# Nine buffers for x, weighted x of the scan on GpSimd, and gate/up weights rounded by ScalarE's conversion to integers

**Profiler page.** The page is one execution under the profiler, slowest core; times in us unless marked ns, Lnnn a source line. Parts: engine busy times, 40 slices in busy tenths (PEclk is TensorE's granted clock), DMA queues, the critical chain, the costliest instruction groups (busy, mean ns, idle before and its releaser), DMA issues.

```text
span 4521.3 us, 51146 instructions; the slowest of 8 cores (4495.9 to 4521.3 us)
## 1 busy us (share of the span) xinstructions
PE 3923.3 (87%) x17396; PEld 1695.4 (37%) x17396; DVE 2101.4 (46%) x2744; ACT 1232.2 (27%) x1929; POOL 291.6 (6%) x398
## 2 busy tenths in 40 slices
PE   5746999998999999999999779888888885557998
PEld 2313433343444444444444333333333331122443
DVE  2667623534111011011011676666666657669556
ACT  2222212322333343343333111111111113333334
POOL 0121010130000000000000000000000000000000
PEclk8867997799999999999999889999999995789999
DMA  7110331045999999998986028888888880335667
GB/s 148 63 61 21 66 67 28 1 93 132 257 239 236 228 231 223 227 237 220 229 222 182 19 58 144 146 142 147 146 146 144 141 120 33 93 110 150 220 196 237
DMA packets 199116, 656.18 MB, mean 145 GB/s; under 512 B 27160, under 2 KB 27480, under 8 KB 198704
## 3 DMA queue, kind: packets, MB, share of 16 engines
q1 hardware_dynamic: 144848, 488.43, 42.9%
q0 software_dynamic: 43776, 147.70, 18.6%
q10 hardware_dynamic: 10240, 16.79, 2.0%
HBM read 740.40 MB, written 25.17 MB: 169 GB/s over the span
## 4 chain that ended last, share of the span: by engine, by line
PE 53%; DMA 19%; DVE 15%; DVEq 6%; issue 4%; ACT 2%; ACTq 0%; SPq 0%; POOL 0%; POOLq 0%
PE pb L462 17%; DMA wt<-fgT 14%; PE pb L474 10%; PE pb L703 6%; PE pb L508 5%; DMA wu<-wuT 3%; PE pb L553 2%; PE pb L878 2%; DVEq L1186 2%; DVE zrun L1155 2%; DVE tqu L1111 2%; DVEq L1109 2%; DVE tqg L1111 2%; DVE td L1201 1%; PE pb L679 1%
## 5 line engine op out<-in xcount | busy, mean ns | idle before, releaser
L607 PE MATMUL pb<-xq,tqu 128*128 128x512 bf16 x2048 | 465.1, 380 | 92.5 <-DVE tqu L1111 92.3
L508 PE MATMUL pb<-z,td 128*128 128x512 bf16 x2048 | 491.6, 395 | 13.1 <-DVE tmp L1215 8.6
L607 PE MATMUL pb<-xq,tqg 128*128 128x512 bf16 x2048 | 467.5, 382 | 32.6 <-DVE utmp L1137 17.0
L462 PE MATMUL pb<-rms,wg 128*128 128x512 bf16 x2048 | 471.0, 384 | 24.9 <-DMA wu<-wuT 18.4
L462 PE MATMUL pb<-rms,wu 128*128 128x512 bf16 x2048 | 462.9, 379 | 0.0
L919 DVE TENSOR_TENSOR g<-stile,pb 128x512 bf16<-128x512 bf16 x128 | 88.1, 688 | 803.2 <-ACT stile L1460 803.2
L1510 ACT ACTIVATE p0w<-p0w 128x1024 f32<-128x1024 f32 x384 | 401.7, 1049 | 204.8 <-DMA p0w<-fgT 105.5
L474 PE MATMUL pb<-g,wd 128*128 128x512 bf16 x2048 | 445.0, 379 | 0.0
L607 PEld LDWEIGHTS pb<-xq,tqu 128*128 128x128 bf16 x2048 | 196.7, 98 | 349.9 <-issue 123.3
L1537 ACT ACTIVATE stile<-utmp 128x512 bf16<-128x512 f32 x128 | 80.6, 630 | 887.2 <-DVE utmp L1137 887.2
L607 PEld LDWEIGHTS pb<-xq,tqg 128*128 128x128 bf16 x2048 | 197.6, 98 | 290.7 <-issue 64.6
(11 more groups left out here) (238 smaller groups left out, 4039.7 us busy)
## 6 DMA issues: line engine op xcount, KB each, us to landing
fdw<-fdT SPq DMA_DIRECT2D x192, 512.0 KB, 4.5
p0w<-fgT SPq DMA_DIRECT2D x128, 512.0 KB, 18.0
p0w<-fuT SPq DMA_DIRECT2D x128, 512.0 KB, 9.7
p0w<-fdT SPq DMA_DIRECT2D x128, 512.0 KB, 9.1
wt<-fgT SPq DMA_DIRECT2D x128, 512.0 KB, 8.1
wt<-fuT SPq DMA_DIRECT2D x128, 512.0 KB, 8.1
wg<-wgT POOLq DMA_DIRECT2D x64, 512.0 KB, 6.5
wu<-wuT POOLq DMA_DIRECT2D x64, 512.0 KB, 10.8
```

The costliest lines, as they stand in the source:

```text
L462: i = e.matmul(pb[p + 4 * ni][:, 0:512], b[f"{w}{m % 2}"][:, j * 128:(j + 1) * 128], b["rms2"][:, j * T + n0:j * T + n0 + 512], start=(j = ...
L508: i = e.matmul(pb[4 + g % 2][:, 0:512], b["td"][:, p * 1024 + (j % 8) * 128:p * 1024 + (j % 8) * 128 + 128], b["z8"][:, j * T + n * 512:j ...
L607: i = e.matmul(pb[wi + 2 * ni][:, 0:512], b[f"{tq}{m % 2}"][:, j * 128:(j + 1) * 128], b["xq"][:, j * T + n0:j * T + n0 + 512], start=(j = ...
```

**Starting point.**

| | us |
|---|---|
| time before, median of 3 runs (4521.16 to 4927.85) | 4530.72 |
| profiled execution, its own time | 4522.81 |
| its span in the profile | 4521.3 |
| TensorE busy | 3923.3 (87%) |
| VectorE busy | 2101.4 (46%) |
| ScalarE busy | 1232.2 (27%) |
| GpSimd busy | 291.6 (6%) |

**Computes.**

```python
def _mamba2(hs, ...):
    zxbcdt = hs @ in_proj_w.T
    z, x, Bm, Cm, dt = split(zxbcdt)
    x, Bm, Cm = split(silu(causal_dwconv(concat(x, Bm, Cm))))
    dt = softplus(dt + dt_bias)
    dA = exp(dt * -exp(A_log))
    # scan: h = h * dA_t + dt_t * x_t B_t ;  y_t = h C_t
    y = (ys + D * x)
    return rmsnorm(y * silu(z), ssm_norm_w) @ out_proj_w.T

def _L0_attn_ref(x):                 # x is a layernorm's output
    h = x + _mamba2(rmsnorm(x))
    n = rmsnorm(h)
    return h + (silu(n @ gate_w.T) * (n @ up_w.T)) @ down_w.T

def weight_quant(w):
    scale = clip(mean(abs(w)), EPS)
    return clip(round(w / scale), -1, 1) * scale
def h_bitlinear(x, w):               # fwht: Hadamard transform, act_quant: 8 bits per token
    return act_quant(fwht(x)) @ weight_quant(w).T
def _L0_ffn_ref(x):
    return h_bitlinear(silu(h_bitlinear(x, w_gate)) * h_bitlinear(x, w_up), w_down)

x = x + _L0_attn_ref(layernorm(x))
x = x + _L0_ffn_ref(layernorm(x))
```

**Modification.** The blocks of x get nine buffer names, of which the later blocks reuse some; the loads of the resident weights start after the fourth block of x has landed. In the head, sums of the next block stand between the projection groups, convolutions between the normalised tiles, and the rows and the prev matmuls between those; the order of the groups follows. The scale matmuls of cs go in pairs on two row groups of 32, one pair after each of 16 z groups, and the last two z groups stand inside the beginning of the scan. The weighted x of the scan is computed by GpSimd. In the second MLP a fourth buffer is there, ScalarE multiplies a quarter by one over the scale and writes it as 32-bit integers in place, VectorE clips it to -1..1 into bf16 in one operation, one quarter between any two evacuations; SiLU is done in place, and the store of the rotated tile is issued by GpSimd.

```diff
+    ("xt5", 132, 128, 2048, F32), ("xt6", 140, 128, 2048, F32),
+    ("xt7", 164, 128, 2048, F32), ("xt8", 172, 128, 2048, F32),
...
-          + [("dt" if k < 0 else "xb", k, 1, n) for k in range(-1, 8) for n in range(2)]
+          + [("dt" if k < 0 else "xb", k, 1, n) for n in range(2) for k in range(-1, 3)]
+          + [("xb", k, 1, n) for k in range(3, 8) for n in range(2)]
...
+XT = (0, 1, 2, 3, 4, 5, 6, 7, 0, 1, 2, 3, 4, 7, 8, 0)
+XLD = [XT[:q].count(XT[q]) + 1 for q in range(16)]
...
             m, q = divmod(i, 4)
-            if i >= 3:
-                e.wait_ge(s("q_w"), i - 2)
-            e.dma_start(out=b[f"wt{i % 3}"], in_=h["fgT" if q < 2 else "fuT"][m, :, (q % 2) * 1024:(q % 2 + 1) * 1024]).then_inc(s(f"wt_ld{i % 3}"), 16)
+            if i == 3:
+                e.wait_ge(s("p5_nrm"), 32)
+            if i >= 4:
+                e.wait_ge(s("q_w"), i - 3)
+            e.dma_start(out=b[f"wt{i % 4}"], in_=h["fgT" if q < 2 else "fuT"][m, :, (q % 2) * 1024:(q % 2 + 1) * 1024]).then_inc(s(f"tw_ld{i % 4}"), 16)
...
             hn, mq = divmod(q, 4)
-            if q >= 13:
-                for i in range(4 * (q - 13), 4 * (q - 13) + 4):
+            if 8 <= q < 13:
+                e.wait_ge(s("x_nrm"), 4 * (q - 8) + 4)
+            elif q == 13:
+                e.wait_ge(s("x_nrm"), 32)
+            elif q == 15:
+                e.wait_ge(s("x_nrm"), 36)
+                for i in range(4):
                     self.sync_ln_store(e, i)
-            if q >= 5:
-                e.wait_ge(s("x_nrm"), 4 * (q - 5) + 4)
-            if q >= 13:
-                e.wait_ge(s("ln_rd"), 4 * (q - 13) + 4)
             src = h["xprevT" if hn < 2 else "xT"][mq * 512:(mq + 1) * 512, 3 + 512 * (hn % 2):515 + 512 * (hn % 2)]
-            e.dma_start(out=b[f"xt{q % 5}"].rearrange("p (k t) -> p k t", k=4),
-                        in_=src.rearrange("(k p) t -> p k t", p=128)).then_inc(s(f"x_ld{q % 5}"), 16)
-        for i in range(12, 32):
+            e.dma_start(out=b[f"xt{XT[q]}"].rearrange("p (k t) -> p k t", k=4),
+                        in_=src.rearrange("(k p) t -> p k t", p=128)).then_inc(s(f"in_ld{XT[q]}"), 16)
...
+        for k in (32, 64):
+            e.dma_start(out=b["selblk"][k:k + 32, :], in_=h["selblk"]).then_inc(s("selb_ld"), 16)
...
+        e.wait_ge(s("h2_st"), 256)
+        for m in range(64):
+            e.wait_ge(s("h128_ev"), 2 * m + 2)
+            for par in range(2):
+                e.dma_start(out=b["z8"][64 * par + m:64 * par + m + 1, :].rearrange("p (j t) -> p j t", j=64),
+                            in_=b[f"stg{m % 2}"][par:128:2, :]).then_inc(s(f"z_st{m % 2}"), 16)
...
+        e.wait_ge(s("in_ld3"), 16)
         e.dma_start(out=b["wdt"].rearrange("p (j c) -> p j c", j=16),
-                    in_=h["winT"][40].rearrange("p (j c) -> p j c", j=16)[:, :, 0:32]).then_inc(s("wres_ld"), 16)
+                    in_=h["winT"][40].rearrange("p (j c) -> p j c", j=16)[:, :, 0:32]).then_inc(s("wres_a"), 16)
         for k in range(8):
-            e.dma_start(out=b["wres"][:, k * 2048:(k + 1) * 2048], in_=h["winT"][16 + k]).then_inc(s("wres_ld"), 16)
-        for k in range(4):
-            self.gpsimd_ring(e, k)
...
+        e.wait_ge(s("ln_rd"), 32)
+        e.wait_ge(s("x_nrm"), 64)
+        for k in range(4):
+            self.gpsimd_ring(e, k)
...
+        e.wait_ge(s("wT_cp"), 2)
+        e.wait_ge(s("ip_mm"), len(GROUPS))
+        for i in range(NCH - 1):
+            e.wait_ge(s("xt_cp"), 9 + i)
+            if i >= 2:
+                e.wait_ge(s("sc_st"), 2 * (i - 1))
+            self.weighted(e, f"xtb{i % 2}", i, f"wxt{i % 2}").then_inc(s("sc_wx"), 1)
...
-        self.tensor_sums(e, 0)
-        self.tensor_sums(e, 1)
-        e.wait_ge(s("wres_ld"), 16 * 9)
-        self.tensor_groups(e, 0, 9)
-        self.tensor_sums(e, 2)
-        self.tensor_groups(e, 9, 18)
-        self.tensor_sums(e, 3)
+        self.tensor_sums(e, 0, 0, 16)
+        self.tensor_sums(e, 1, 0, 16)
+        e.wait_ge(s("wres_a"), 64)
+        for g in range(18):
+            if g == 4:
+                e.wait_ge(s("wres_b"), 80)
+            self.tensor_groups(e, g, g + 1)
+            if g % 9 < 8:
+                self.tensor_sums(e, 2 + g // 9, 2 * (g % 9), 2 * (g % 9) + 2)
         self.tensor_weights(e, 0)
         e.wait_ge(s("cv_out"), 16)
...
             self.tensor_turn(e, i, i)
             if i:
                 self.tensor_prev(e, i - 1)
+            if i % 2:
+                self.tensor_groups(e, 18 + i // 2, 19 + i // 2)
         self.tensor_prev(e, NCH - 1)
         zg = FIRST[("z", 0, 1, 0)]
-        self.tensor_groups(e, 18, zg + 1)
+        self.tensor_groups(e, 22, zg + 1)
         self.tensor_weights(e, 1)
         e.wait_ge(s("pexp"), 1)
         e.matmul(pb[4][:, 0:128], b["selpar"][32:64, :], b["pexp"][32:64, :], start=True, stop=True).then_inc(s("P_mm"), 1)
         e.wait_ge(s("P_cp"), 1)
-        for k in range(32):
+        for k in range(30):
             if k:
                 self.tensor_groups(e, zg + k, zg + k + 1)
-            self.tensor_cscale(e, k)
+            if 4 <= k < 20:
+                self.tensor_cscale(e, 2 * k - 8)
+                self.tensor_cscale(e, 2 * k - 7)
         self.tensor_scan(e)
         self.tensor_outproj(e)
...
-            e.wait_ge(s("x_nrm"), 32 * half + 16 * (n + 1))
+            if kind != "dt":
+                e.wait_ge(s("x_nrm"), 32 * half + 16 * (n + 1))
...
+                    e.wait_ge(s("x_nrm"), 32 * half + 16 * n + j + 1)
...
+    def bank(self, g):
+        return g % 3 if g < len(GROUPS) - 2 else 7 - len(GROUPS) + g
...
+        r0 = 32 + 32 * n
+        e.matmul(self.pb[3 + n][:, 0:512],
+                 b["selblk"][r0:r0 + 32, blk * 128:(blk + 1) * 128], b["expL"][r0:r0 + 32, 512 * n:512 * n + 512], start=True, stop=True).then_inc(s("cs_mm"), 1)
...
+        self.tensor_groups(e, last - 2, last - 1)
         self.tensor_bc(e, 0)
+        self.tensor_groups(e, last - 1, last)
...
-        wt = b[f"wt{i % 3}"]
         if m >= 2 and q == 0:
             e.wait_ge(s("t_u"), 2 * (m - 1))
-        e.wait_ge(s(f"wt_ld{i % 3}"), 16 * (i // 3 + 1))
-        e.tensor_scalar(b["sgn6"], wt, b["abc3"][:, 3 + wi:4 + wi], None, OP.is_lt)
-        e.drain()
-        tq = b[("tqg" if wi == 0 else "tqu") + str(m % 2)]
-        e.scalar_tensor_tensor(tq[:, hf * 1024:(hf + 1) * 1024], wt, b["abc3"][:, wi:wi + 1],
-                               b["sgn6"], OP.is_gt, OP.subtract).then_inc(s("q_w"), 1)
-        e.drain()
+        e.wait_ge(s("q_r"), i + 1)
+        w, tq = b[f"wt{i % 4}"], b[("tqg" if wi == 0 else "tqu") + str(m % 2)]
+        e.tensor_scalar(tq[:, hf * 1024:(hf + 1) * 1024], w.bitcast(I32), -1.0, 1.0, OP.max, OP.min).then_inc(s("q_w"), 1)
     def vector_gu6(self, e):
...
                 self.vector_up(e, m - 1, 1)
             if m + 1 < 64:
                 self.vector_quant6(e, 4 * m + 4)
-                self.vector_quant6(e, 4 * m + 5)
             self.vector_gate(e, m, 0)
             if m + 1 < 64:
-                self.vector_quant6(e, 4 * m + 6)
+                self.vector_quant6(e, 4 * m + 5)
             self.vector_up(e, m, 0)
             if m + 1 < 64:
+                self.vector_quant6(e, 4 * m + 6)
+            self.vector_gate(e, m, 1)
+            if m + 1 < 64:
                 self.vector_quant6(e, 4 * m + 7)
-            self.vector_gate(e, m, 1)
         self.vector_up(e, 63, 1)
...
         self.vector_norm1(e, 0)
+        for m in range(16):
+            self.vector_normed(e, 0, m)
         self.vector_norm1(e, 1)
+        for m in range(16):
+            self.vector_normed(e, 1, m)
+            if m % 2:
+                self.vector_conv(e, m // 2)
         e.drain()
         e.tensor_copy(b["hal"].rearrange("p (j t) -> p j t", j=16),
                       b["rm1"].rearrange("p (j t) -> p j t", j=16)[:, :, 509:512]).then_inc(s("hal"), 1)
-        for u in range(8):
-            self.vector_conv(e, u)
         self.vector_norm1(e, 2)
-        for u in range(8, 16):
-            self.vector_conv(e, u)
-        self.vector_rows(e, 0)
+        for m in range(16):
+            self.vector_normed(e, 2, m)
+            if m == 3:
+                self.vector_rows(e, 0)
+            if m == 9:
+                self.vector_rowsw(e, 0)
+            if m % 2:
+                self.vector_conv(e, 8 + m // 2)
         self.vector_norm1(e, 3)
-        e.wait_ge(s("wT_mm"), 1)
-        e.tensor_copy(b["wT"], pb[3][:, 0:256]).then_inc(s("wT_cp"), 1)
-        e.drain()
-        for i in range(NCH):
-            e.wait_ge(s("xt_cp"), i + 1)
-            if i:
-                e.wait_ge(s("prev_mm"), i)
-            self.vector_wx(e, "xtb0" if i % 2 == 0 else "xtp1", i, "wxp").then_inc(s("wxp"), 1)
+        for m in range(16):
+            self.vector_normed(e, 3, m)
+            i = m // 2
+            if m == 1:
+                e.wait_ge(s("wT_mm"), 1)
```

(125 more changed lines are left out.)

68 lines of the change are left out of this document (35 added, 33 removed).

**Forecast.** The prediction took TensorE or the DMA engines, nearly equal, to bound gate/up, and ideally VectorE the head. Terms of 100, 105 and 20 us summed to 225 us less: 4300 us, range 4215 to 4400.

**After the run.** The kernel now needs 5.6% less time.

The changed kernel takes 4288.93 to 4293.54 us, the kernel before 4521.16 to 4581.73 us; the ratio is 0.944, with a 95% interval of 0.933 to 0.955. In some executions of either kernel the cores of one die run at a lower clock throughout (the medians over all executions are 4416.06 and 4556.23 us), and the ratio and all kernel times given here leave these cores out. The span of the profiled execution went from 4521.3 to 4288.7 us, 232.6 us less.

A forecast was written before the change was run, and what follows sets the result against it.

The forecast's parts named there:

- gate/up of the second MLP: Second MLP's gate/up: one m falls from 16.34 to 14.7 us as loads stay in flight, 100 us in some 62 periods.
- the mixer's head: Mixer's head: sums, normalisation, convolutions and projections overlap and x no longer waits for five buffers, 105 us.
- three smaller things: Paired scale matmuls, two groups inside the scan and GpSimd's weighted x: 20 us allowed, without a row of its own.
- The way to the other side: DMA contention keeps m at 16.34 us, head gains nothing, GpSimd stalls seven scan chunks by 5 us: 4555 us; slower 0.03.

**Why the prediction was right in its size and partly wrong in its reasons.**

The forecast was 4300 us, 225 us less than before, as the sum of 100 us from gate/up of the second MLP, 105 us from the mixer's head and 20 us from three smaller things. Measured were about 4290 us, and 232.6 us less by the spans. That the sum came out within 8 us is in part luck: gate/up gave 32 us more than its term, and stretches that had no term gave 24 us back.

**The main cause.** Two stretches make the gain: gate/up of the second MLP, from its first to its last group of gate matmuls, went from 1059.5 to 927.7 us (-131.8), and the head, up to the end of the projections with resident weights, from 455 to 357 us (-98). In gate/up TensorE had waited for weights that could not be loaded before a buffer came free; with a fourth buffer the stage runs at TensorE's pace, 14.25 us per m (a pair of gate and up tiles) where it was 16.34. With the old order, two compares on VectorE and the rotated tile's stores issued by ScalarE, as before, but four buffers, the stage took 929.0 us; the same with three buffers took 1053 to 1059 us on all eight cores.

**Gate/up, right in mechanism, too small in size.** I had 14.7 us for one m, since TensorE's work (14.25) and the DMA engines' (0.88 of 16.34, 14.4) seemed about equal. The step that failed is to take the DMA engines' busy share for their work. After the change the share is 0.91, but 166 GB/s pass where it was 145 GB/s at 0.88: the same 2.4 MB per m kept the engines busy for 14.4 us before and for 13.0 us (0.91 of 14.25) after. The share said little on how much more the queues could carry, and TensorE alone sets the pace: 300.00 of 300 us busy, 14.25 us for one m. That mis-sized the term, 100 us instead of 131.8.

**Gate/up, which part did it.** I gave the gain to three parts together: the fourth buffer, the spread order and the shorter work of VectorE. Each was judged by runs (length of the stage):

| order on VectorE | made ternary by | stores issued by | three buffers, us | four buffers, us |
|---|---|---|---|---|
| old | VectorE, two compares | ScalarE | 1053 to 1060 (before), 1053 to 1059 | 929 to 930 |
| old | VectorE, two compares | GpSimd | 969 to 983 | 929 to 930 |
| new | VectorE, two compares | GpSimd | 952 to 985 | 929 to 930 |
| new | ScalarE's rounding, one clip | GpSimd | 928 to 931 | 928 to 929 (after) |

Each entry is the stage over the eight cores of one execution. With four buffers none of the other parts matters, not even that VectorE works for 222 of 300 us instead of 115. With three, stores on GpSimd bring 70 to 91 us, the order nothing that stands out of the range of the cores, and the rounding with the short clip the other 21 to 57. So the change holds two sufficient ways to the same floor, and the gain is not their sum. That the rounding frees VectorE is real and was worth nothing beside the buffer. The Trainium skill, page Perfetto Trace Analysis, section Optimization Strategy (of Identifying Performance Opportunities), says that the same gap repeating on the engine that should be saturated "can mean there isn't enough SBUF/PSUM for the next tile to be allocated (buffer count, tile sizes)". The trace agrees: a load of about 11.1 us stood on the chain in every 16.34 us, and one buffer more removed it. Why the issuer of the stores counts with three buffers stays open. Between 2700 and 3300 us the median load of a gate tile (fgT) landed after 8.1 to 10.7 us before and after 7.4 to 8.2 us with the stores on GpSimd, but with the same stores put back on ScalarE one core showed 3.9 us, in a stage as long as before, so these medians do not settle it. When the stores start hardly differs: in the traces read, the first is issued some 0.1 us behind the copy of the tile with ScalarE and 0.6 us with GpSimd.

**The head, right.** I had 105 us by overlap of sums, normalisation, convolutions and projections, and by buffers for x. It was 98.3 us. With x in five buffers and all else changed, the projections with resident weights ended at 411.9 us, against 357.0 with nine and 455.3 before: the new order alone brings 43 us, the buffers on top of it 55. How much the buffers would bring in the old order was not run, so the split holds in this sequence only. What is left is mostly VectorE: from 148 to 338 us it is busy for 170 of 190 us and TensorE for 129, and TensorE's longest waits there are for VectorE's weighted x of the half before (31.4 us in all). One of these windows, after (length; busy us of TensorE, its weight loads, VectorE, ScalarE and GpSimd with the instructions; clock; DMA share; GB/s):

```profile
236.00:296.00 60.00, 24.28 (x217) 13.97 (x218) 59.15 (x44) 12.35 (x14) 28.64 (x16) 0.67 0.19 71
```

**The three smaller things, right in sum, from one of them.** The allowance was 20 us for paired scale matmuls, two groups inside the scan and weighted x on GpSimd. The pairs gave nearly all of it, by the rows of the traces; no run undid them alone. Before, a projection group and one scale matmul of two f32 passes (start, us, instruction):

```profile
588.29 3.63 PE L703 MATMUL pb<-rm,wr 128*128 128x512 bf16 x16
591.85 1.12 PE L749 MATMUL pb<-expL,selblk 32*128 32x512 f32 x2
```

After, a group and two scale matmuls on different groups of 32 rows:

```profile
498.00 3.63 PE L741 MATMUL pb<-rm,wr 128*128 128x512 bf16 x16
501.56 1.13 PE L792 MATMUL pb<-expL,selblk 32*128 32x512 f32 x4
```

Two cost as much as one, so 16 times about 1.16 us (from 4.61 us per group to the 3.45 us of one without) are saved, 18.6 us. The Trainium skill, page TensorEngine Tiling (Array Packing), section Key Properties, has it that tiles of the array operate independently and can run matmuls in parallel; the trace agrees, 1.13 us for four passes against 1.12 us for two. The two groups moved into the scan saved some 7 us ahead of it and made its first chunk 6 us longer (31.1 us, not 25.1). Weighted x on GpSimd gave next to nothing: with it back on VectorE a chunk of the scan took 26.1 us at the lower clock, as with GpSimd, and 21.4 us at the upper one, against 20.4 to 21.2 us. In most of the scan TensorE is granted half its clock, 1.2 GHz (0.50), and is busy all the time (19.87 to 20.00 of 20 us from 660 to 740 us), so there nothing that VectorE gives up shortened it.

**What was given back.** The prediction had no term for losses, and there were some. The scan's fifth and sixth chunk took 31.7 and 26.2 us, not 27.5 and 21.4, since the clock came back to its upper level later. Windows of the slowest core, before and then after:

```profile
840.00:860.00 20.00, 19.60 (x106) 7.07 (x105) 11.33 (x23) 5.27 (x9) 4.25 (x3) 0.69 0.01 1
```

```profile
720.00:740.00 20.00, 20.00 (x89) 6.26 (x87) 7.17 (x18) 4.31 (x8) 0.00 (x0) 0.50 0.00 1
740.00:760.00 20.00, 20.00 (x81) 6.57 (x79) 6.73 (x17) 5.61 (x9) 3.62 (x1) 0.54 0.00 1
760.00:780.00 20.00, 19.27 (x130) 7.81 (x126) 11.60 (x28) 8.30 (x14) 7.26 (x4) 1.00 0.00 1
```

The clock is up about 125 us behind the first turn of the scan before, about 155 us after. On another core of the same execution after it is up (1.00) in the whole window from 720 to 740 us, so the moment differs from core to core by as much. The first seven chunks took 171 to 174 us on all cores before, and 174 us on three cores, 182 on two and 188 on three after. The spans of the cores go by it: 4260 to 4266, 4272 to 4275 and 4277 to 4289 us. And stores by GpSimd hold up the end of gate/up, where TensorE's wait for the last of them went from 11.59 to 17.49 us, and with the stores put back on ScalarE (old order, two compares, four buffers) it was 11.59 us again. The rotation's first matmuls, before and then after:

```profile
3730.07 3.47 PE L631 MATMUL pb<-z,c_h64d 128*128 128x512 bf16 x8 [11.59 <-DMA z<-stg]
```

```profile
3488.66 3.57 PE L661 MATMUL pb<-z,c_h64d 128*128 128x512 bf16 x8 [17.49 <-POOLq L233]
```

**The way to the other side.** That the DMA engines would get more contended and keep one m at 16.34 us, that the head's engines would each wait for the slower one and gain nothing, and that GpSimd would stall the scan's chunks by 5 us: none of the three happened. One m took 14.25 us, the head gained 98 us, and a chunk took as long with GpSimd as with VectorE.

**What to carry to other kernels.**

When a load stands on the chain in every period, count the buffers first: one more buffer can bring the whole stage to its floor, and the faster work of other engines added beside it then gives nothing on top. Read a high DMA busy share together with the GB/s that it moved before it is taken as a bound. An operation that is moved to a free engine pays only if its old engine was on the path; the duration of one period, with and without the move, tells it.

**What the runs showed of the hardware that was not expected.**

- The DMA engines' busy share said little on what they carried in this stage: 0.88 at 145 GB/s with three buffers; at 166 GB/s with four it was 0.91, and 0.95 with four and two compares on VectorE.
- With three buffers and the same 128 KB stores, the stage took 1053 to 1059 us when ScalarE issued them and 969 to 983 us when GpSimd did; with four buffers 929 to 930 us either way.
- ScalarE writes a 128x1024 f32 tile as 32-bit integers in 1139 ns on the mean, and VectorE clips it from integers to bf16 in 0.69 us, less than the first of the two compares took on f32 (748 ns):

```profile
2834.92 0.69 DVE L1157 TENSOR_SCALAR tqg<-wt 128x1024 bf16<-128x1024 int32 x1 [1.87 <-ACT wt L1616]
```
